# Edge scores of a graph block: GpSimd's gathers written out without index copies, key loads on ScalarE's queue

**Profiler page.** One profiled execution on the slowest core, in us unless ns is written; L12 is line 12 of the kernel. 1 busy time (PEld: TensorE's weight loads), 2 busy tenths in 40 slices (PEclk: granted clock), 3 DMA queues, 4 the chain that ended last, 5 costly groups with the idle time before them and its releaser, 6 DMA issues. The chain is left out here.

```text
span 6915.0 us, 90989 instructions
## 1 busy us (share of the span) xinstructions
PE 4207.2 (61%) x19460; PEld 3392.2 (49%) x19461; DVE 2740.3 (40%) x5930; ACT 733.4 (11%) x1539; POOL 3083.1 (45%) x3149
## 2 busy tenths in 40 slices
PE   4688888888366765299434444444444444657991
PEld 3577777777255544177323333333333433445660
DVE  4232333333888875144333333333333333440005
ACT  0122222222000001022100000000000000011110
POOL 1166666664144432400546666662666666120004
PEclk8888888887699986699655656655555555558995
DMA  6455555554155533222321111111111111011213
GB/s 222 114 162 158 163 161 162 165 159 126 62 170 173 172 120 115 80 64 64 98 59 28 29 28 28 28 28 28 28 28 28 28 29 28 8 42 48 73 55 77
DMA packets 413373, 594.05 MB, mean 86 GB/s; under 512 B 95618, under 2 KB 319906, under 8 KB 411319
## 3 DMA queue, kind: packets, MB, share of 16 engines
q1 hardware_dynamic: 291467, 348.01, 15.1%
q0 software_dynamic: 104768, 200.65, 11.4%
q10 hardware_dynamic: 17052, 44.41, 1.7%
HBM read 390.13 MB, written 207.04 MB: 86 GB/s over the span
## 5 line engine op out<-in xcount | busy, mean ns | idle before, releaser
L1830 POOL DMA_INDIRECT big<-t_d,src_tiles x1564 | 1507.1, 964 | 920.4 <-issue 427.0
L2053 PE MATMUL v_bank<-big,v_oh 128*128 x3328 | 708.4, 390 | 1331.3 <-issue 625.8
L2053 PEld LDWEIGHTS v_bank<-big,v_oh 128*128 128x128 f32 x3328 | 655.8, 296 | 1424.7 <-issue 1423.4
L639 POOL DMA_INDIRECT se_xj<-xl_d,se_idx x832 | 842.5, 1013 | 371.5 <-issue 235.0
L1908 DVE TENSOR_TENSOR big<-big,v_bank 128x64 f32 x1664 | 368.1, 221 | 1543.0 <-issue 1415.3
L736 PE MATMUL se_z_ps<-big,se_oht 128*128 x1664 | 567.2, 471 | 141.6 <-issue 137.8
L1010 PE MATMUL ae_bank<-ae_v,ae_oh 128*128 128x266 f32 x1664 | 456.7, 433 | 222.8 <-DVE big L994 180.7
L965 POOL TENSOR_TENSOR ae_v<-ae_v,ex 128x1536 f32<-128x1536 f32 x104 | 298.1, 2866 | 508.5 <-DMA ae_v<-xj_d 508.5
L682 DVE TENSOR_TENSOR se_z<-se_z_ps,se_xj 128x528 f32<-128x528 f32 x416 | 291.2, 706 | 582.2 <-PE se_z_ps L736 262.1
L1010 PEld LDWEIGHTS ae_bank<-ae_v,ae_oh 128*128 128x128 f32 x1664 | 344.6, 212 | 334.8 <-DVE big L994 221.2
L758 PEld LDWEIGHTS se_al_ps<-atta,se_zt 128*128 128x128 f32 x3328 | 479.3, 222 | 30.6 <-issue 30.3
(11 more groups left out here) (398 smaller groups left out, 5550.8 us busy)
## 6 DMA issues: line engine op xcount, KB each, us to landing
xj_d<-se_xj SPq DMA_DIRECT2D x208, 528.0 KB
ae_v<-xj_d SPq DMA_DIRECT2D x208, 528.0 KB
big<-t_d,src_tiles POOLq DMA_INDIRECT x1564
buf_d<-ex ACTq DMA_DIRECT2D x10, 2048.0 KB
e_xs<-buf_d SPq DMA_DIRECT2D x106, 128.0 KB
y_d<-e_y SPq DMA_DIRECT2D x106, 128.0 KB
se_xj<-xl_d,se_idx POOLq DMA_INDIRECT x832
v_xt<-xnt_d SPq DMA_DIRECT2D x98, 128.0 KB
```

What stands on the lines that cost most here:

```text
L639: nc.gpsimd.indirect_dma_start(half_of(u)[:, k, :], None, table, bass.IndirectOffsetOnAxis(ap=idx[:, u, k:k + 1], axis=0)).then_inc(landed ...
L1830: nc.gpsimd.indirect_dma_start(rows[:, t % RING, :], None, table, bass.IndirectOffsetOnAxis(ap=m.srct[:, t:t + 1], axis=0)).then_inc(lande ...
L2053: last = nc.tensor.matmul(bank[u][:, k * MH:(k + 1) * MH], oh[:, u, k, :], of_block(rows, at[k]), start=True, stop=True)
```

**Old kernel.**

| what | value |
|---|---|
| time, median of 3 | 6905.77 us (6889.51 to 6907.13) |
| profiled execution: own time, span | 6916.73 us, 6915.0 us |
| mean granted clock of TensorE, whole span | 0.724 of full speed |
| edge scores: first index copy to last start of an add | 260.55 to 1701.6 us |
| 16 key loads on SyncE's queue | start 260.52 us, 5.81 us of issue |
| first gather starts; first add of gathered rows | 261.59 us; 297.66 us |
| GpSimd after its first 16 gathers | idle 36.68 us, until 320.54 us |
| unrolled gathers of the two convolutions (L1830), straight from an index table | 1564, mean 964 ns; 427.0 us of idle put down to issue |

**Reference program.**

```python
edge_index = jnp.stack([src, dst])
xn = _layernorm(x, axis=-1)
x = x + _L0_gnn_ref(xn, edge_index, edge_weight, ...) + ...

def _L0_gnn_ref(x, edge_index, edge_attr, W_l, b_l, W_r, b_r, att, bias):
    N, E, D, H, C = (2500, 40000, 256, 8, 32)   # only H and C are used
    x_l = (x @ W_l + b_l).reshape(n, H, C)
    x_r = (x @ W_r + b_r).reshape(n, H, C)
    x_j = x_l[src]
    g = jax.nn.leaky_relu(x_r[dst] + x_j, NEG_SLOPE)
    alpha = jnp.einsum('ehc,hc->eh', g, att)
    ...
```

**Patch.** GpSimd's loop becomes straight code of 208 halves. The copy of indices, its wait, the small tile and two semaphores go; each indirect DMA reads its column of the source table. The 16 key loads are issued by ScalarE at the start of the stage instead of SyncE, and ScalarE waits for them at its end.

```diff
-        idx = sb("idx", [P, 4, HS], U32)
...
             def _(pool):
-                def gather(h, u, r):
-                    if at_least(h, 4):
+                for h in range(2 * NG):
+                    u, r = h % 4, h // 4
+                    if h >= 4:
                         pool.wait_ge(landed[u], 16 * HS * r)
                         pool.wait_ge(s["z_ready"], 2 * h - 6)
                         pool.wait_ge(stored[u], 16 * r)
-                    nc.gpsimd.tensor_copy(idx[:, u, :], m.src[:, bass.ds(h * HS, HS)]).then_inc(s["indexed"], 1)
-                    pool.wait_ge(s["indexed"], h + 1)
-                    pool.sem_inc(s["issued"], 1)
                     for k in range(HS):
+                        t = h * HS + k
                         nc.gpsimd.indirect_dma_start(half_of(u)[:, k, :], None, table,
-                                                     bass.IndirectOffsetOnAxis(ap=idx[:, u, k:k + 1], axis=0)).then_inc(landed[u], 16)
-                pipeline(pool, 2 * NG, 4, (0, gather))
+                                                     bass.IndirectOffsetOnAxis(ap=m.src[:, t:t + 1], axis=0)).then_inc(landed[u], 16)
 
             @block.sync
             def _(sp):
-
-                kd = m.key_d[0:NS, :].rearrange("(c j) e -> c (j e)", c=CH)
-                for c in range(CH):
-                    sp.dma_start(key[c * H:(c + 1) * H, :], kd[c].partition_broadcast(H)).then_inc(s["keys"], 16)
-
...
                 pipeline(sp, 2 * NG, 4, (0, store))
-                sp.wait_ge(s["keys"], 16 * CH)
...
             @block.scalar
             def _(act):
+                kd = m.key_d[0:NS, :].rearrange("(c j) e -> c (j e)", c=CH)
+                for c in range(CH):
+                    act.dma_start(key[c * H:(c + 1) * H, :], kd[c].partition_broadcast(H)).then_inc(s["keys"], 16)
+
...
                 pipeline(act, NS // 2, 2 * GP, (0, one_hot_turned), (5, absolute))
+                act.wait_ge(s["keys"], 16 * CH)
```

More of the change, by code:

```diff
@@ L621, in score_edges @@
         s = {n: m.sem("se_" + n) for n in
-             "indexed issued xj0 xj1 xj2 xj3 st0 st1 st2 st3 oh_ready oht_made oht_ready z_made z_ready zt_made zt_ready att_made al_ready keys".split()}
+             "xj0 xj1 xj2 xj3 st0 st1 st2 st3 oh_ready oht_made oht_ready z_made z_ready zt_made zt_ready att_made al_ready keys".split()}
         landed, stored = [s[f"xj{u}"] for u in range(4)], [s[f"st{u}"] for u in range(4)]
```

**Effect.** Slower: a run takes 1.6% more time than it did.

| | before | after |
|---|---|---|
| time, median of 8 runs each, one chip | 6894.78 us (6889.51 to 6907.13) | 7003.57 us (6990.40 to 7029.11) |
| ratio | | 1.0157, 95% interval 1.0141 to 1.0173 |
| profiled execution: span, clock | 6915.0 us, 0.724 | 7023.8 us, 0.716 |
| edge scores, first add to last add | 297.7 to 1701.6: 1404.0 us | 299.7 to 1805.3: 1505.6 us |

The kernel became slower by 109 us. Of the 108.8 us between the two spans, 101.6 lie between the first and the last add of the edge scores.

The account below looks back on a forecast made before the run. The prediction took GpSimd's gather issue to pace fast phases and a slowed TensorE the rest; 5.75 instead of 6.67 us per half-group, over 208, saves 190 us, giving 6710 us, 8 times in 10 between 6610 and 6810.

Parts of the forecast that it names:

- GpSimd paces the fast phases: Edge scores: GpSimd's gather issue, about 6.05 us per half-group of four gathers, sets the pace while TensorE's clock is high.
- the clock's shares in a sum: Edge scores: 70% of time at 6.01 us per half-group, 30% at 9.0 (slowed TensorE), matching the profiled 6.67 us.
- The copy (0.20 us) and its wait (0.63 us) go: GpSimd's edge-score loop: removing both leaves four gathers and four 0.30 us gaps, 5.26 us per half-group.
- A half takes 5.75 us, 190 us saved: Edge scores: a half-group of four gathers falls from 6.67 to 5.75 us, saving 190 us over 208.
- The way to end slower, longer low-clock phases after a fuller ring, 6955 us: Edge scores: faster ring filling brings 60% low clock instead of 30%, 6.9 us per half-group; slower given 0.03.
- Key loads on another queue return some 5 us: Start of the edge scores: moving key loads lets the first stores go earlier, possibly returning some 5 us.
- Everything after the stage only shifts: After the edge scores: later work only moves in time, with no saving or loss of its own.

**Why the prediction was wrong.**

The main cause of the measured 109 us: the copy of indices and its wait had also been a pause of 1.0 us behind every four gathers, and without it GpSimd issues gathers eight at a time, for 10 us. While such a run lasts, TensorE's completion signals come late, and most of them come in a bunch 1 to 2 us behind its end. VectorE and ScalarE stood idle although TensorE's work was done by the ends that the profile models, for more than 5 us 36 times where it had been 15 times (420 to 1680 us of the span), and for up to 7.2 us. Short waits of this kind were there before as well, and their sum per half stayed (3.7 and 3.4 us); the long ones cost the time. TensorE then runs out of work itself: its longest idle time grew from 2.8 to 4.9 us, and the share of the time at the lower level of its clock from 30% to 38% (420 to 1250 us). With the copy and its wait alone put back, ahead of every four gathers, the kernel took 0.9960 of the time of the kernel before, where the change took 1.0157 on one chip and 1.0209 on another. With them ahead of every two gathers, no wait of this kind was over 1 us.

- **GpSimd paces the fast phases: wrong, and the failed step.** I took GpSimd's own time, 6.05 us per half (four gathers), for the pace while TensorE's clock is high, because it agreed with the clock's shares in a sum (0.7 / 6.01 + 0.3 / 9.0). The agreement was chance. VectorE waited for gathered rows only twice in the stage, at its start, 52.6 us in all, and rows lay landed 12.4 us before they were added; so issuing them earlier could bring nothing. After the change they lay 15.9 us. With the copy and wait ahead of every two gathers, where GpSimd does pace, VectorE waits 159 times for rows and they lie 0.15 us. What the pace hung on instead is TensorE's late signals, for which the sum has no term.
- **The copy (0.20 us) and its wait (0.63 us) go: right as a count, wrong in its worth.** GpSimd's busy time per half fell from 4.25 to 4.08 us, and its idle time rose from 2.42 to 3.08 us. With the copy and wait twice in each half, so with more work on GpSimd, the kernel took 0.9914 of the time before.
- **A half takes 5.75 us, 190 us saved: wrong.** It took 7.14 us from 700 to 1500 us. TensorE's starving did not shrink with faster gathers, it grew.
- **The way to end slower, longer low-clock phases after a fuller ring, 6955 us: the right sign by another road.** I had a fuller ring followed by 60% of the time at the lower clock, which by my own sum is 7.0 us per half and about 6975 us, not 6.9 and 6955. The share grew to 38%, with which that sum (0.62 / 5.26 + 0.38 / 9.0) gives 6.25 us, not 7.14, so the clock alone does not explain the loss. As far as the runs show, it follows the stalls: with the same bytes loaded by SyncE instead of gathers on GpSimd it stood at 1.00 and a half took 5.19 us, with 209 GB/s of traffic instead of 150.
- **Key loads on another queue return some 5 us: not found.** The first add came at 299.7 us instead of 297.7. With them back on SyncE's queue the first add of the changed kernel came at 298.3 us, and the kernel took 1.0204 of the time before on its chip.
- **Everything after the stage only shifts: right.** 101.6 of the 108.8 us between the two profiled spans lie in the stage.

What stays open is the road by which a gather holds up a signal of TensorE. The Trainium skill, SBUF — State Buffer, section "Who interferes with whom", says that of the engines' ports to SBUF only the pair shared by VectorE and GpSimd causes contention, and that TensorE's ports are its own. No run here shows the ports. The traces show that TensorE's signals, not only VectorE's work, come late while GpSimd gathers (up to 7.2 us), and that loads of the same bytes from SyncE cure it (at most 0.13 us). Three more things are not shown: whether the indirect form of the gather or the length of its issue matters (plain loads issued by GpSimd take 0.54 us each instead of 1.0 and hold up nothing), whether any pause other than this copy and wait would do, and whether tracing has a part in it, since records too are lost mainly while gathers run.

**What to carry to other kernels.**

Before making a producer faster, look in the waits for who waited for what it produces: two waits in a stage of 208 halves say that it is ahead, however busy it looks. A copy or wait that looks free to remove, between indirect DMAs, may be the pause in which other engines' signals come through, as it was here; take it out alone, and look at the waits of the engines that share nothing with it. Where gathers run beside matmuls, try shorter runs of them: with a pause ahead of every two, this stage took 1419 us from its first add to its last, with one ahead of every four 1432 us on the same chip.

**What the runs showed of the hardware.**

- While GpSimd issues indirect DMAs back to back, the engines that read TensorE's results start up to 7.2 us behind the end of its work, and its recorded semaphore updates bunch at up to 6.5 per us 1 to 2 us behind the run's end. In runs of two gathers with a pause of 1.0 us between them no start was over 1.0 us late, and without such gathers none over 0.13 us. Recorded updates of VectorE and ScalarE are not late in any run: they stand 0.01 us behind the end of an instruction.
- Plain DMAs issued by GpSimd, 0.54 us each, do not do this (starts at most 0.13 us late, a half in 5.01 us).
- The cost differs between chips: the same change took 1.0157 of the time before on one and 1.0209 on another, with 38% and 44% of the time at the lower level of TensorE's clock (420 to 1250 us).
- A gather that meets VectorE's one-hot of 1.21 us can grow from 0.95 to 2.0 us. After the change 161 of 832 gathers overlapped one; 92 of these stayed under 1.0 us, and none of the other 671 took over 0.97 us. One that grew to 1.92 us (timeline after):

```profile
1006.55 1.21 DVE L660 TENSOR_TENSOR se_oh<-iota,dl_steps 128x1024 bf16<-128x1024 f32 x1
1006.67 1.92 POOL L637 DMA_INDIRECT se_xj<-xl_d,src_steps  x1 [0.30 <-issue]
```
